# Order of the first two pairs of units, with parts of two sums moved to a DMA

## The diff under test

In program order, VectorE now runs: clamps of units 0 and 1, `refine(1)`, the sum of unit 0, clamps of unit 2, the sum of unit 1, `hats(1)`, clamps of unit 3, all second and last parts of batch 1 (two of the four second parts were ScalarE's), then the squares of units 0 and 1 and the sums of units 2 and 3. TensorE and ScalarE are reordered to match. In the sums of units 0 and 1 the last 2048 of 4616 columns are added by a DMA issued on GpSimd's queue. The small tiles of batch 1 move out of Z to Y and PT. Of the transfers for the first units, unit 0's go ahead of the others'.

```diff
+SHARE = FB - 4 * BANK
...
+        yf = Y[:].rearrange("p t c -> p (t c)")
...
-                 [Z[:, 2 + i // 10, ws + M * (i % 10):ws + M * (i % 10 + 1)] for i in range(13)]]
+                 [yf[:, 9 * P + M * i:9 * P + M * (i + 1)] for i in range(3)]
+                 + [yf[:, M * i:M * (i + 1)] for i in range(4)]
+                 + [pt1[:, 2 * ws + M * i:2 * ws + M * (i + 1)] for i in range(6)]]
...
+        root_sum = [sem(f"root_sum{u}") for u in range(2)]
...
-            for u in range(U):
-                first_queries(u, 0)
+            first_queries(0, 0)
...
-                first_queries(u, 1)
-                first_queries(u, 2)
...
+                    first_queries(u, i)
...
+            for u in range(2):
+                pool.wait_ge(roots_ready, u + 1)
+                nc.gpsimd.dma_start(Z[:, u, SHARE:FB], X[:, u, SHARE:FB], accum_op=ALU.add).then_inc(root_sum[u], 16)
...
-            def split_parts(b):
+            def first_parts(b):
...
+            def second_parts():
...
-                    act.wait_ge(r1_ready, 4 * b + k + 1)
-                    nc.scalar.copy(split[b][:, s, 1, n * BANK:(n + 1) * BANK], PS[:, QKV_BANKS[k], :]
+                    act.wait_ge(r1_ready, k + 1)
+                    nc.scalar.copy(split[0][:, s, 1, n * BANK:(n + 1) * BANK], PS[:, QKV_BANKS[k], :]
...
-            split_parts(0)
+            first_parts(0)
+            second_parts()
...
-            exponentials(1)
...
+                if isinstance(g, int) and unit(g, u) < 2:
+                    act.wait_ge(root_sum[u], 16)
...
+                nc.scalar.preload_act_table_set("natural_log_exp_and_others")
...
-                    split_parts(1)
-                nc.scalar.preload_act_table_set("natural_log_exp_and_others")
-                if first:
-                    act.wait_ge(stored[1], 16 * 2 * PARTS)
+                    exponentials(1)
...
+                if begin:
+                    first_parts(1)
+                if first:
+                    act.wait_ge(stored[1], 16 * 2 * PARTS)
...
-            def other_parts(b):
-                second_part(b, 0)
-                second_part(b, 1)
-                for k in range(4):
-                    last_part(b, k)
...
-            other_parts(0)
+            for k in range(2):
+                second_part(0, k)
+            for k in range(4):
+                last_part(0, k)
...
-            refine(1)
...
+                if isinstance(g, int) and unit(g, u) < 2:
+                    nc.vector.tensor_tensor(Z[:, u, 0:SHARE], Z[:, u, 0:SHARE], X[:, u % 2, 0:SHARE],
+                                            ALU.add).then_inc(sum_ready, 1)
+                    return
...
-            def dve_step(g, h, begin=False, first=False, last=False, end=False):
-                if begin:
-                    clamps(g, 0, first=True)
+            def dve_step(g, h, last=False, end=False):
...
-                    clamps(g, 2 * h + 1, first=first)
-                if begin:
-                    hats(1)
-                else:
-                    square(*prev(g, h)[1])
-                if not first:
-                    save(*prev2(g, h)[0])
+                    clamps(g, 2 * h + 1)
+                square(*prev(g, h)[1])
+                save(*prev2(g, h)[0])
...
-                if not first:
-                    save(*prev2(g, h)[1])
+                save(*prev2(g, h)[1])
...
-                if begin:
-                    other_parts(1)
-                    spikes()
-                    dve.wait_ge(stored[0], 16 * 2 * PARTS)
-                    for u in range(U):
-                        dve.wait_ge(stacks[u], NSTK)
-                if h and not first:
+                if h:
...
-                    clamps(*after(g, h)[0], first=first and not h)
+                    clamps(*after(g, h)[0])
...
-            dve_step(0, 0, begin=True, first=True)
-            dve_step(0, 1, first=True)
+            clamps(0, 0, first=True)
+            clamps(0, 1, first=True)
+            refine(1)
+            add_roots(0, 0)
+            dve.wait_ge(stored[0], 16 * 2 * PARTS)
+            for u in range(U):
+                dve.wait_ge(stacks[u], NSTK)
+            clamps(0, 2, first=True)
+            add_roots(0, 1)
+            hats(1)
+            clamps(0, 3, first=True)
+            for k in range(4):
+                second_part(1, k)
+            for k in range(4):
+                last_part(1, k)
+            spikes()
+            square(0, 0)
+            square(0, 1)
+            add_roots(0, 2)
+            add_roots(0, 3)
+            clamps(1, 0)
+            square(0, 2)
...
-            def split_rests(b):
-                for k in range(4):
-                    n, s = k // 2, k % 2
-                    pe.wait_ge(hat_ready, 2 * b + n + 1)
-                    if not b:
-                        pe.wait_ge(qkv_out, NT // 2 + k + 1)
-                    if b:
-                        pe.wait_ge(h3_ready, k + 1)
-                    transposes(QKV_BANKS[k], [uq[:, NT * b + 4 * n + i, s * C:(s + 1) * C] for i in range(4)]
-                               ).then_inc(hatT_ready, 1)
-                for k, part in SPLIT_ORDER:
-                    n, s = k // 2, k % 2
-                    if part == 0:
-                        pe.wait_ge(h1_ready, 4 * b + k + 1)
-                    elif k < 2:
-                        pe.wait_ge(h2v_ready, 2 * b + k + 1)
-                    else:
-                        pe.wait_ge(h2a_ready, 2 * b + k - 1)
-                    mm(PS[:, QKV_BANKS[k], :], nidentb[:], split[b][:, s, part, n * BANK:(n + 1) * BANK],
-                       start=False, stop=True, skip_group_check=True).then_inc((r1_ready, r2_ready)[part], 1)
+            def hat_transposes(b, k):
+                n, s = k // 2, k % 2
+                pe.wait_ge(hat_ready, 2 * b + n + 1)
+                if b:
+                    pe.wait_ge(h3_ready, k + 1)
+                else:
+                    pe.wait_ge(qkv_out, NT // 2 + k + 1)
+                transposes(QKV_BANKS[k], [uq[:, NT * b + 4 * n + i, s * C:(s + 1) * C] for i in range(4)]
+                           ).then_inc(hatT_ready, 1)
+            def split_rest(b, k, part):
+                n, s = k // 2, k % 2
+                if part == 0:
+                    pe.wait_ge(h1_ready, 4 * b + k + 1)
+                elif b:
+                    pe.wait_ge(h2v_ready, 2 + k + 1)
+                elif k < 2:
+                    pe.wait_ge(h2v_ready, k + 1)
+                else:
+                    pe.wait_ge(h2a_ready, k - 1)
+                mm(PS[:, QKV_BANKS[k], :], nidentb[:], split[b][:, s, part, n * BANK:(n + 1) * BANK],
+                   start=False, stop=True, skip_group_check=True).then_inc((r1_ready, r2_ready)[part], 1)
...
-            split_rests(0)
+            for k in range(4):
+                hat_transposes(0, k)
+            for k, part in SPLIT_ORDER:
+                split_rest(0, k, part)
...
-                if begin:
+                if not first or begin:
...
-                        scores(g, 0, i, first=True)
-                for i in range(NP):
-                    scores(g, 2 * h + 1, i, first=begin)
-                if begin:
-                    split_rests(1)
+                        scores(g, 2 * h + 1, i, first=begin)
...
+            for i in range(NP):
+                scores(0, 0, i, first=True)
...
+            for i in range(NZB):
+                scores(0, 3, i)
+            for k in range(4):
+                hat_transposes(1, k)
+            for i in range(NZB, 2 * NZB):
+                scores(0, 3, i)
+            for k in range(4):
+                split_rest(1, k, 0)
+            for i in range(2 * NZB, NP):
+                scores(0, 3, i)
+            for k in range(4):
+                split_rest(1, k, 1)
```

## The computation

```python
def _expmap0_split(u):
    mink = -u[..., :1] ** 2 + jnp.sum(u[..., 1:] ** 2, axis=-1, keepdims=True)
    nomin = jnp.sqrt(jnp.maximum(mink, 1e-08))
    return jnp.cosh(nomin), jnp.sinh(nomin) * u[..., 1:] / nomin
# per batch and head, on q, k, v of the normalised input:
neg_inner = tq @ tk.T - sq @ sk.T
dist = arccosh(maximum(neg_inner, 1.0 + 1e-07))
attn = softmax(where(causal, -dist ** 2 / sqrt(D), -inf), axis=-1) * spike_mask
y = attn @ v
```

## The kernel as it stood

| | before |
|---|---|
| median of 3 runs | 737.16 us (734.08 to 740.54) |
| profiled execution, its own time | 736.81 us |
| its span | 735.0 us |
| VectorE busy | 632.5 us, 86% |
| ScalarE busy | 623.7 us, 85% |
| TensorE matmul busy | 606.8 us, 83% |
| GpSimd busy | 116.0 us, 16% |
| mean granted TensorE clock | 0.85 |

### Profiler output for the unedited kernel

The page is one execution under the profiler, slowest core; times in us unless marked ns, Lnnn a source line. Parts: engine busy times, 40 slices in busy tenths (PEclk is TensorE's granted clock), DMA queues, the critical chain, the costliest instruction groups (busy, mean ns, idle before and its releaser), DMA issues.

```text
span 735.0 us, 10691 instructions
## 1 busy us (share of the span) xinstructions
PE 606.8 (83%) x3529; PEld 347.7 (47%) x3529; DVE 632.5 (86%) x1144; ACT 623.7 (85%) x507; POOL 116.0 (16%) x78
## 2 busy tenths in 40 slices
PE   4747557888989889887988888888897989869996
PEld 2423124453636454544445454545363636456574
DVE  6889999979998998989898989898989898975162
ACT  2448598998999998989899999999999999996441
POOL 4033015211110111112111211120103020311000
PEclk9975657887989887989779887989798979899999
DMA  4024220101010100000000000000000000000000
GB/s 118 0 40 105 84 54 6 30 1 29 2 30 1 28 2 17 12 16 12 14 14 14 14 14 14 14 14 14 14 14 14 0 1 1 0 1 1 1 29 30
DMA packets 13563, 15.11 MB, mean 21 GB/s; under 512 B 2400, under 2 KB 7904, under 8 KB 13536
## 3 DMA queue, kind: packets, MB, share of 16 engines
q1 hardware_dynamic: 12496, 14.18, 7.2%
q10 hardware_dynamic: 1040, 0.58, 0.4%
HBM read 9.50 MB, written 4.19 MB: 19 GB/s over the span
## 4 chain that ended last, share of the span: by engine, by line
PE 42%; ACT 21%; issue 17%; DVE 15%; another core or an unknown queue 1%; DMA 1%; SPq 1%; DVEq 1%; ACTq 0%
PE PS L997 14%; ACT X L482 8%; PE PS L1005 6%; DVE Z L731 6%; PE PS L1021 5%; PE PS L980 5%; ACT Z L483 4%; DVE Z L744 4%; ACT PT L492 4%; ACT Z L472 2%; PE PS L1032 2%; PE PS L983 2%; PE PS L1063 2%; PE PS L1074 1%
## 5 line engine op out<-in xcount | busy, mean ns | idle before, releaser
L731 DVE TENSOR_SCALAR_CACHE_REDUCE Z<-PS 128x512 f32<-128x512 f32 (+3 forms) x384 | 193.0, 554 | 33.0 <-PE PS L980 20.3
L997 PE MATMUL PS<-ident,Z 128*128 128x128 f32 x1152 | 188.4, 290 | 35.5 <-ACT PT L492 34.8
L492 ACT ACTIVATE PT<-PS 128x512 f32<-128x512 f32 x288 | 163.3, 602 | 34.3 <-PE PS L1005 24.3
L740 DVE TENSOR_TENSOR Z<-Z,X 128x4616 f32<-128x4616 f32 x32 | 178.7, 5589 | 0.0
L997 PEld LDWEIGHTS PS<-ident,Z 128*128 128x128 f32 x1152 | 146.9, 151 | 60.6 <-ACT PT L492 39.5
L744 DVE TENSOR_TENSOR Z<-Z 128x4616 f32<-128x4616 f32 x32 | 160.2, 5006 | 1.1 <-ACT Z L472 1.1
L980 PE MATMUL PS<-Ks,Qs 64*128 64x512 bf16 (+3 forms) x384 | 135.5, 396 | 30.0 <-DVE Z L731 22.4
L1021 PE MATMUL PS<-PT,Vg 128*18 128x512 f32 (+7 forms) x768 | 125.7, 678 | 26.9 <-DVE yS L751 26.9
L343 POOL TENSOR_TENSOR Dg<-nident,Z 128x1024 bf16<-128x1024 f32 x32 | 65.3, 2042 | 483.0 <-DVE Z L744 483.0
L472 ACT ACTIVATE Z<-Z 128x4616 f32<-128x4616 f32 x32 | 129.7, 4057 | 0.0
L482 ACT ACTIVATE X<-Z 128x4616 f32<-128x4616 f32 (+1 forms) x32 | 127.1, 3973 | 2.6 <-DVE Z L735 2.4
(11 more groups left out here) (145 smaller groups left out, 363.5 us busy)
## 6 DMA issues: line engine op xcount, KB each, us to landing
Qs<-qk_parts SPq DMA_DIRECT2D x56, 48.0 KB
Ks<-qk_parts SPq DMA_DIRECT2D x56, 48.0 KB
qk_parts<-Z SPq DMA_DIRECT2D x6, 256.0 KB, 4.0
qk_parts<-PT SPq DMA_DIRECT2D x6, 256.0 KB, 3.2
xres<-in_L_attn_x SPq DMA_DIRECT2D x4, 256.0 KB, 5.6
out<-X SPq DMA_DIRECT2D x4, 256.0 KB, 2.4
Qs<-qk_parts SPq DMA_DIRECT2D x28, 32.0 KB
Ks<-qk_parts SPq DMA_DIRECT2D x28, 32.0 KB
```

The lines of the kernel that those rows point to most:

```text
L492: nc.scalar.activation(PT[:, u % 2, k, :], PS[:, T0 + k % NTB, :], ACT.Exp, scale=-SIGMA).then_inc(p_ready, 1)
L731: nc.vector.tensor_scalar(Z[:, u, own:own + w], PS[:, Z0 + i % NZB, 0:w], ONE_EPS, None, ALU.max, ALU.min, accum_out=Z[:, u, col:col + 1]) ...
L740: nc.vector.tensor_tensor(Z[:, u, 0:FB], Z[:, u, 0:FB], X[:, u % 2, :], ALU.add).then_inc(sum_ready, 1)
L997: mm(PS[:, bank, o:o + P], Z[:, u, OFF[t] + jt * P:OFF[t] + (jt + 1) * P], ident[:], is_transpose=True, start=(o == 0), stop=True, skip_gr ...
```

## Forecast, written ahead of the run

VectorE and ScalarE together were taken to set the pace; gains of 4.3 and about 1 us were offset by 1.3, 3.7 and 2 to 3 us added on VectorE. Forecast 738 us, range 731 to 745.

## Timing with the edit

Change in run time: +1.1%.

The changed kernel takes 745.25 us (median of 20 runs, 741.23 to 754.11) beside 737.47 us for the kernel before in the same series: a ratio of 1.0109, 95% interval 1.0087 to 1.0131, or 8 us slower. The profiled execution has a span of 744.9 us. Ratios here leave out runs more than 1.5% above the fastest of their kernel, so they need not be the quotient of the two medians given.

What follows compares the result with a forecast made beforehand.

Steps and rivals of the forecast that it cites:

- VectorE reaches the sums of units 2 and 3 at about 110 us: On VectorE, after gains and added work, these sums would start at about 110 us, no earlier than before (108.61 us).
- The wait for TensorE: Batch 1's transposes now stand between the clamps of unit 3, a stall of 2 to 3 us on VectorE.
- `refine`: `refine(1)`, once hidden under the landing of unit 0's last transfer, would add 3.7 us on VectorE.
- The two second parts: Two second parts of batch 1 added to VectorE's work would cost 1.3 us.
- ScalarE's lead: ScalarE ends unit 3's roots some 6 us earlier, then waits; second pair's first logarithm starts within a microsecond of before.
- Some of it in slack: VectorE would start the second pair 1 to 3 us later than before, some of that delay falling in slack.
- The diagonal: Unit 0's diagonal matrix, needed by the exponentials, would come near 112 us; the bins then arrive one by one.
- The DMA sums: Sums of units 0 and 1 shrink from 9.69 to 5.4 us; each 1 MB DMA takes 8 to 10 us.
- The forecast's way to a slower kernel: Accumulating DMA takes 20 us, unit 1's logarithm and work behind it wait: 8 us more, 746 us; slower had chance 0.14.
- Unit 0's transfers first: Unit 0's transfers skip three others' issues but still wait for the last part: a gain of about 1 us.

## Afterwards

### Why the prediction was wrong

Forecast were 738 us, 731 to 745, and no change as the likeliest; measured were 745.25 against 737.47 us, slower by 1.1%. The main cause: VectorE sets the pace in this stretch, and the new order brings waits and work onto its queue that the old order hid. From its first clamp to the end of the sums of units 2 and 3, VectorE's idle time for stores and TensorE grew from 1.3 to 10.1 us; those sums end 9.25 us later and the roots of unit 4 start 9.0 us later. The largest single item is a wait of 5.46 us for the stores of batch 0's parts, which an accumulating DMA issued ahead of the last two of them held up.

- **The step that failed: "VectorE reaches the sums of units 2 and 3 at about 110 us".** It was 116.16 us. The forecast's own terms (108.61 - 4.3 - 1 + 1.3 + 3.7 and a stall of 2 to 3 us) come to 110.3 to 111.3 us, so 5 to 6 us are missing from them. The sum had no entry for the store of batch 0's parts to HBM, though the diff moves the wait for it from 86 us to 70 us and puts 1 MB of accumulating DMA beside it. The clamps of unit 2 waited 5.46 us for it. With the DMA taken out that wait was zero (they started at 72.67 us, straight behind the sum) and no store took more than 5.1 us, where the last had taken 10.65 us; so contention made it.
- **The wait for TensorE was right in size, and larger in this profile.** Forecast 2 to 3 us, measured 4.0 us (2.42 and 1.59 us) in the clamps of unit 3. In the five other kernels with the new order it was 2.3 to 2.8 us; the rest goes with a lower TensorE clock in this one execution, see the end.
- **`refine` was too large.** Forecast 3.7 us, measured 2.8 us (64.77 to 67.53 us). In its old place two of its six instructions took 0.83 us and two 0.50 us, with GpSimd's operations on 128x256 tiles running beside them; in the new place, after those, each took 0.42 or 0.43 us. Put back in its old place in the changed kernel, it showed the same 0.83 and 0.50 us again.
- **The two second parts were too large.** Forecast 1.3 us, measured 0.2 us for the whole stretch of batch 1's parts (4.56 us before, 4.79 us now): two more casts, but the short waits for TensorE between them are gone.
- **ScalarE's lead did not come.** Forecast were the roots of unit 3 done some 6 us earlier and the next logarithm within a microsecond of before. The roots ended 0.9 us earlier (110.95 against 111.84 us), as the logarithm of unit 1 had waited 5.79 us for VectorE's sum, which stands behind the clamps of unit 2 and so behind the stores. The next logarithm started 6.1 us later (124.56 against 118.44 us).
- **What VectorE loses and gains, in us:** first clamp earlier -1.1, shorter sums -4.2, `refine` exposed +2.8, batch 1's parts +0.2, stores +5.5, clamps of unit 3 with their waits for TensorE +3.8, all other clamps +0.6, a second collision with GpSimd in the later sums +1.7 (13.24 against 11.54 us). Together +9.3; the sums' end moved by +9.25.
- **"Some of it in slack" was wrong.** I took ScalarE as the engine that sets the pace from the first exponential on, because it had almost no gaps there. Over all eight kernels measured the start of unit 4's roots moves with the end of VectorE's sums, to within 1.2 us. When the square of unit 0 was moved ahead of batch 1's last parts, the first exponential came 6.4 us sooner (112.27 against 118.70 us), the next logarithm then waited 3.46 us for VectorE, and the gain passed on was VectorE's 3 us. Both engines are nearly full here; the one that others end up waiting for was VectorE.
- **The diagonal: the mechanism was right.** It was blocked by the square that follows directly, and was done at 118.0 us, 1.8 us after that square, not at 112 us, since the squares came late. The bins came one by one, as forecast. Moving the square of unit 0 apart gave 1.90 instead of 6.5 us for it, as work that reads PSUM then ran beside it.
- **The DMA sums: the size was right, the danger wrong.** The first DMA, issued while the stores were going out, took 11.3 us and the second, issued 2.6 us before the last store had landed, 7.5 us; the median is 9.4 us (8 to 10 forecast), and the logarithms waited 0.25 us. The forecast's way to a slower kernel, 746 us, had this DMA taking 20 us and holding the logarithm up; the time came close to it by another road, the stores that share the DMA engines, so that the 746 us were luck. Alone in the old order the DMA sums make the kernel 5.6 us faster (ratio 0.9924, 0.9891 to 0.9957); there they were issued behind the last store and delayed none. In the new order they bring nothing that can be measured: 1.0109 with them, 1.0111 without.
- **Unit 0's transfers first: right.** TensorE began 0.9 us earlier (50.34 against 51.22 us).

Open: the price of the stores' wait by itself. Issuing the stores ahead of the transfers of units 1 to 3 made the operands of units 0 and 1 late by 3.2 us together, and the last stack of the first four units landed only at 75.00 us, so the wait moved and the time stayed at 1.0104 of before. Taking the DMA sums out removed the wait but gave VectorE 4.2 us of adding back, and the time stayed at 1.0111. The new order cannot be called costly beyond scatter once the other losses are out: with the sums whole, the square moved and `refine` back the ratio was 1.0023 (0.9988 to 1.0058), though VectorE's sums still ended 2.0 us late, counted from the moment at which that execution entered the stretch.

The Trainium skill, "SBUF — State Buffer", section "SBUF: two separate sides", says of the port pair that VectorE and GpSimd share: "exclusive lock, not a bandwidth split". By it the diagonal would wait for the whole of a VectorE sum or square and then hold VectorE up for its own 1.9 us. The trace agrees: two whole sums with two diagonals beside them took 13.24 us, with one 11.53 us, so 1.7 us for each, and two squares, with the diagonal kept waiting behind them, 9.84 us.

### What to carry to other kernels

When an order is changed, list for each instruction that moves earlier every wait it carries, a store that must have read the old data as much as an operand, and ask when that wait ends with the new traffic beside it. Compare the moments of issue too: the 1 MB DMA issued ahead of the last two stores made them take 9.4 and 10.65 us, and issued behind the last one it delayed none (4.2 us at most). If two engines are both nearly full, ask which of them the other ends up waiting for when one part is made faster; the gaps in the old trace do not tell. Try the parts of a mixed change alone: here the DMA sums alone were a gain of 0.8% that the reordering turned into a loss of 1.1%.

### What the runs showed of the hardware

TensorE's clock came up at different times in executions of the same instructions. Busy time of each engine (us, instructions), granted clock, DMA share and GB/s: the changed kernel, then the one with the square moved, whose instructions are the same up to 100 us.

```profile
92.00:95.00 3.00, 2.78 (x12) 1.32 (x12) 1.05 (x3) 2.45 (x4) 0.00 (x0) 0.50 0.00 0
95.00:101.00 6.00, 4.72 (x12) 1.15 (x11) 4.37 (x18) 5.99 (x3) 0.00 (x0) 0.50 0.00 0
```

```profile
92.00:95.00 3.00, 2.95 (x15) 1.50 (x14) 1.33 (x5) 2.50 (x4) 0.00 (x0) 0.84 0.00 0
95.00:101.00 6.00, 3.56 (x13) 1.09 (x12) 5.77 (x19) 5.99 (x3) 0.00 (x0) 0.90 0.00 0
```

Both come from the same 3.6 us of transposes after 6.5 us without work. At 0.50 (1.2 GHz) three of the subtractions took 1.49 us and VectorE then waited 1.59 us; with the clock near 2.4 GHz they took 0.81 us and it waited 0.20 us. In the four other kernels with the new order it waited 0.20 to 0.37 us at this place. Some 1.4 us of the differences between these profiles are of this kind, and no run tells why the clock rose in one and not in the other.

An accumulating DMA of 1 MB from SBUF to SBUF landed in 11.3 us (beside the late stores) and 7.5 us in the changed kernel, in 7.8 and 6.9 us in the old order, and cost GpSimd's queue about 1 us each.
